# Heads of the grouped attention taken two at a time, and the first stacks made by selection matmuls

## The diff under test

Two heads are taken per pair of slots: a use named "max" or "exp" now holds two neighbouring PSUM banks (1024 columns), four matmuls fill it, and one maximum or exponential instruction reads it. Pairs for maxima are banks 0, 1 or 6, 7; for exponentials 2, 3 or 6, 7. The stacks of sequence 0 are no longer made by DMA: GpSimd builds selection matrices out of the identity, 32 matmuls pick and place the rows of `split` in PSUM, and VectorE and ScalarE copy them to `q_st` and `k_st` (step "e", in four parts). The other three sequences' stacks still come by DMA. The order of the first steps, the slots of the steps between the heads, and the places of the early dense items are all given anew, and the product with the values comes one slot earlier. GpSimd waits for the end of some of its own instructions. The core of the diff:

```diff
@@ -27,20 +27,32 @@
 LAG = 12
-PV_LAG = LAG + 2
+PV_LAG = LAG + 1

 NSTACK = 3
-M_STEPS = [("mT0", 8, 8), ("mT1", 16, 16)]
-C_STEPS = [("uT0", 30, 30), ("uT1", 31, 31), ("cT", 33, 33), ("wo", 35, 35), ("square", 36, 36), ("h2", 37, 37),
-           ("h2T", 40, 40), ("router", 42, 42)]
-ROUTE_STEPS = [("route_exp1", 42, 42), ("route_top", 44, 44), ("route_exp2", 44, 44), ("route_weights", 45, 45)]
-FIRST_STEPS = """f0 g0 xn0 f1 z0 q0 g1 s0 xn1 s1 p0 f2 q1 o0 p1 s2 g2 o1 s3 n0 p2 xn2 h0 o2 k0 p3 t0
-                 q2 o3 s4 n1 w0 f3 s5 h1 p4 k1""".split()
-MIXED_STEPS = {0: "g3 o4", 1: "p5 xn3", 2: "o5", 3: "q3 n2", 4: "s6", 5: "s7", 6: "h2", 7: "p6 w1", 8: "k2 o6 m0", 9: "p7",
-               10: "o7", 11: "n3 m1", 13: "h3", 15: "k3 m2 m3", 18: "m4", 27: "c3", 31: "w2", 42: "m5 m6 m7 m8", 47: "w3"}
-BANKS = {"turn": (0, 1, 6), "proj": (2, 3, 7), "sum": (4, 5), "misc": (4, 5)}
-EARLY_AT = {47: 1, 62: 1}
-EARLY_FROM, EARLY_EVERY = 64, 2
+SEQ_STEPS = {
+    0: [("mT0", 11, 11), ("mT1", 14, 15), ("uT0", 30, 31), ("uT1", 30, 31), ("cT", 33, 33),
+        ("wo", 34, 36), ("square", 35, 37), ("h2", 38, 40), ("h2T", 42, 42), ("router", 55, 56)],
+    1: [("mT0", 6, 8), ("mT1", 15, 16), ("uT0", 31, 31), ("uT1", 31, 31), ("cT", 32, 33),
+        ("wo", 35, 36), ("square", 36, 36), ("h2", 36, 40), ("h2T", 43, 43), ("router", 46, 46),
+        ("route_exp1", 47, 48), ("route_top", 47, 51), ("route_exp2", 53, 53),
+        ("route_weights", 49, 56)],
+    2: [("mT0", 10, 11), ("mT1", 15, 15), ("uT0", 31, 32), ("uT1", 34, 34), ("cT", 34, 36),
+        ("wo", 39, 39), ("square", 40, 43), ("h2", 46, 48), ("h2T", 55, 60), ("router", 57, 61)],
+    3: [("mT0", 8, 8), ("mT1", 15, 15), ("uT0", 37, 38), ("uT1", 39, 42), ("cT", 48, 49),
+        ("wo", 52, 53), ("square", 54, 55), ("h2", 59, 59), ("h2T", 59, 59), ("router", 64, 64),
+        ("route_exp1", 69, 73), ("route_top", 69, 80), ("route_exp2", 76, 82),
+        ("route_weights", 91, 94)],
+}
+FIRST_STEPS = """f0 g0 xn0 q0 f1 s0 g1 f2 xn1 z0 s1 g2 p0 q1 xn2 p1 s2 o0 o1 p2 q2 s3 o2 s4 p3 j0 p4 t0 n0 h0 f3
+                 o3 k0 s5 g3 n1 e0 xn3 m0 h1""".split()
+MIXED_STEPS = {1: "e1", 3: "k1 p5 e2", 5: "e3 o4 o5 q3", 6: "n2", 7: "s6 w0 m1 s7", 9: "p6 p7", 10: "h2 k2 o6",
+               11: "o7", 16: "n3", 17: "m2", 21: "h3", 22: "k3", 30: "w1", 32: "m3", 38: "m4", 41: "c3 m5 m6 w2",
+               43: "m7", 53: "m8", 54: "w3", 56: "i0", 71: "i0", 74: "i0", 93: "i0", 97: "i0", 98: "i0",
+               101: "i0", 128: "i0 i0", 129: "i0", 130: "i0", 138: "i0"}
+BANKS = {"turn": ((0,), (1,), (6,)), "proj": ((2,), (3,), (7,)), "sum": ((4,), (5,)), "misc": ((4,), (5,)),
+         "max": ((0, 1), (6, 7)), "exp": ((2, 3), (6, 7)), "gate": ((0,), (1,), (6,)), "up": ((2,), (3,), (7,))}
+ITEMS = []
 WARM = 11
...
@@ -48,11 +60,16 @@

-    place, taken, count = {}, {}, {}
+
+    place, taken, count, last = {}, {}, {}, {}
     for n, (kind, use) in enumerate(uses):
-        bank = min(kinds[kind], key=lambda i: taken.get(i, i - 8))
-        place[use] = (bank, count.get(bank, 0))
-        taken[bank], count[bank] = n, count.get(bank, 0) + 1
+        banks = min(kinds[kind], key=lambda choice: max(taken.get(i, i - 8) for i in choice))
+        before = {last[i][0]: last[i][1] for i in sorted(banks, key=lambda i: last[i][1] if i in last else 0) if i in last}
+        head = banks[0]
+        place[use] = (banks, count.get(head, 0), sorted(before.items()))
+        count[head] = count.get(head, 0) + 1
+        for i in banks:
+            taken[i], last[i] = n, (head, count[head])
     return place
...
@@ -108,11 +124,12 @@
         order.append(("a", i))
-        order += [step_of(text) for text in MIXED_STEPS.get(i, "").split()]
-        if i in EARLY_AT or i >= EARLY_FROM and (i - EARLY_FROM) % EARLY_EVERY == 0:
+        for text in MIXED_STEPS.get(i, "").split():
+            if text[0] != "i":
+                order.append(step_of(text))
+                continue
             order += item(begun)
-            if i <= last_exp:
-                tanh_items.append(begun)
+            tanh_items.append(begun)
             begun += 1
...
@@ -135,13 +152,15 @@
             uses.append(("proj", ("qk2", i)))
+        if stage == "e":
+            uses += [("misc", ("stq", i)), ("misc", ("stk", i))]
         if stage == "w":
...
         if stage == "a":
-            if i < NHEADS:
-                uses.append(("turn", ("max", i)))
-            if 0 <= i - LAG < NHEADS:
-                uses.append(("proj", ("exp", i - LAG)))
+            if i < NHEADS and i % 2 == 0:
+                uses.append(("max", ("max", i // 2)))
+            if 0 <= i - LAG < NHEADS and i % 2 == 0:
+                uses.append(("exp", ("exp", (i - LAG) // 2)))
             if 0 <= i - PV_LAG < NHEADS and (i - PV_LAG) % 4 == 3:
...
@@ -163,7 +181,8 @@

-        banks = [ctx.enter_context(nc.psum_tensor(f"bank{i}", [P, 512], F32)) for i in range(8)]
+        pairs = [ctx.enter_context(nc.psum_tensor(f"bank{2 * i}", [P, 1024], F32)) for i in range(4)]
+        banks = [pairs[i // 2][:, i % 2 * 512:(i % 2 + 1) * 512] for i in range(8)]
         filled = [sem(f"filled{i}") for i in range(8)]
...
@@ -223,6 +242,8 @@
         whi, wlo = sb("whi", [D, NEXP * 2 * FF], F32R), sb("wlo", [D, NEXP * 2 * FF], F32R)
+        sel_q, sel_k = (w[:, (NEXP - 3) * 2 * FF:(NEXP - 1) * 2 * FF].rearrange("p (c g m) -> p c g m", c=2, g=NG)
+                        for w in (whi, wlo))
         warm = whi[:, (NEXP - 1) * 2 * FF:]
...
@@ -246,29 +267,29 @@
         def b_of(use):
-            return banks[place[use][0]]
+            held = place[use][0]
+            return banks[held[0]] if len(held) == 1 else pairs[held[0] // 2][:]

...

-            bank, before = place[use]
-            if before:
-                eng.wait_ge(emptied[bank], before)
+            for head, releases in place[use][2]:
+                eng.wait_ge(emptied[head], releases)

...
@@ -321,7 +342,6 @@
                 copy_pads(sp, b)
-            stack(sp, 0, (0, 1))
             for b in range(1, NSTACK):
...
@@ -379,8 +402,21 @@

+            def select_rows():
+
+                step(nc.gpsimd.memset(sel_q.rearrange("p c g m -> p (c g m)").bitcast(F32), 0.0))
+                step(nc.gpsimd.memset(sel_k.rearrange("p c g m -> p (c g m)").bitcast(F32), 0.0))
+                heads = ident[:].rearrange("p (i d g) -> p i g d", i=2, d=DH)
+                for part in range(2):
+                    for i in range(2):
+                        one = heads[:, i].unsqueeze(2).broadcast_to([P, NG, 2, DH])
+                        rows_q = sel_q[:, part, :, 32 * i:32 * i + 32].rearrange("p g (a c d) -> p g a c d", a=2, c=2)
+                        nc.gpsimd.tensor_copy(rows_q[:, :, part], one).then_inc(sel_ready, 1)
+                        rows_k = sel_k[:, part, :, 32 * i:32 * i + 32].rearrange("p g (a c d) -> p g a c d", a=2, c=2)
+                        nc.gpsimd.tensor_copy(rows_k[:, :, :, part], one).then_inc(sel_ready, 1)
+
             def clear_maxima(b):
-                is_full(pool, ("exp", NH * (b - NSTACK + 1) - 1))
+                is_full(pool, ("exp", NH * (b - NSTACK + 1) // 2 - 1))
                 pool.wait_ge(w_split, 5)
...
@@ -392,15 +428,19 @@
+                if e == NEXP - 3:
+                    is_full(pool, ("stk", NQ - 1))
...
@@ -431,11 +473,13 @@
                 elif stage == "z":
-                    pool.wait_ge(norm1_out, 2)
-                    pool.wait_ge(xb_ready, 1)
+                    pool.wait_ge(norm1_out, 3)
+                    pool.wait_ge(xb_ready, 2)
                     clear_pads(i)
...
                     tables()
+                elif stage == "j":
+                    select_rows()
                 elif stage == "m":
...
@@ -496,9 +540,22 @@
                 if b >= 2:
-                    act.wait_ge(stacked[b - 2], 256)
+                    if b == 2:
+                        is_full(act, ("stk", NQ - 1))
+                    else:
+                        act.wait_ge(stacked[b - 2], 256)
                 nc.scalar.copy(split[:, b % 2, 0].rearrange("p q s -> p (q s)"),
                                b_of(("qk2", b))[:]).then_inc(hi_ready, 1)
+
+            def stack_keys(i):
+                gs = 2 * i
+                if i == 0:
+                    act.wait_ge(pads_ready, 1)
+                is_full(act, ("stk", i))
+                nc.scalar.copy(k_st[0:32, 0, gs:gs + 2, :].rearrange("p g s -> p (g s)"),
+                               b_of(("stk", i))[0:32]).then_inc(k_half, 1)
+                nc.scalar.copy(k_st[32:64, 0, NG + gs:NG + gs + 2, :].rearrange("p g s -> p (g s)"),
+                               b_of(("stk", i))[32:64]).then_inc(free(("stk", i)), 1)

...
@@ -550,12 +607,13 @@
                 n = slot - LAG
-                if 0 <= n < NHEADS:
-                    is_full(act, ("exp", n))
+                if 0 <= n < NHEADS and n % 2 == 0:
+                    use = ("exp", n // 2)
```

(127 more changed lines are left out.)

## The program it belongs to

```python
x = x + tanh(g_xattn[0]) * xattn(layernorm(x), ctx_768, Wq, bq, Wk, bk, Wv, bv)   # one head, 128 wide
x = x + tanh(g_ffn[0]) * ffn(layernorm(x), ...)

def ffn(X, ...):                       # B=4, S=256, d=128, N_HEADS=16, D_HEAD=8
    h = rmsnorm(X, norm1_w)
    q = (h @ wq).reshape(B, S, 16, 8)
    k = (h @ wk).reshape(B, S, 16, 8)
    v = (h @ wv).reshape(B, S, 16, 8)
    scores = einsum('bshd,bthd->bhst', q, k) / sqrt(8)
    attn = softmax(scores, axis=-1)
    X = X + einsum('bhst,bthd->bshd', attn, v).reshape(B, S, d) @ wo
    h2 = rmsnorm(X, norm2_w).reshape(B * S, d)
    probs = softmax(h2 @ router_w)     # 8 experts
    topw, topi = top_k(probs, 2)       # weights: softmax of the two values
    shared = swiglu(h2, sh_gate, sh_up, sh_down)                # d_ff = 256
    eout = einsum('etf,efd->etd', silu(h2 @ e_gate) * (h2 @ e_up), e_down)
    return X + shared + einsum('etd,te->td', eout, combine)
```

## Where the time went without the edit

| | before |
|---|---|
| median of 3 runs, us | 245.76 (245.37 to 247.09) |
| profiled execution, us | 245.03 |
| its span, us | 243.2 |
| TensorE (PE) busy, us | 198.6 (82%) |
| VectorE (DVE) busy, us | 155.4 (64%) |
| ScalarE (ACT) busy, us | 100.4 (41%) |
| GpSimd (POOL) busy, us | 46.1 (19%) |
| TensorE idle for the first stacks, us | 7.8 |
| mean granted TensorE clock, share of full | 0.921 |

### One profiled run, no edit

One profiled execution on the slowest core, in us unless ns is written; L12 is line 12 of the kernel. 1 busy time (PEld: TensorE's weight loads), 2 busy tenths in 40 slices (PEclk: granted clock), 3 DMA queues, 4 the chain that ended last, 5 costly groups with the idle time before them and its releaser, 6 DMA issues.

```text
span 243.2 us, 4326 instructions
## 1 busy us (share of the span) xinstructions
PE 198.6 (82%) x1543; PEld 172.0 (71%) x1543; DVE 155.4 (64%) x402; ACT 100.4 (41%) x199; POOL 46.1 (19%) x71
## 2 busy tenths in 40 slices
PE   7793875087582999889888589999999699999995
PEld 5461753075471876767767478887999699999994
DVE  2868363158758566576677865646778875565553
ACT  2753223000441578777578355562232322212220
POOL 3776011014004026312842000110011000000000
PEclk9999595559889599999999999999999979999999
DMA  5939435555305873577400000000000000000000
GB/s 153 280 83 170 71 56 64 64 64 64 37 24 67 98 114 89 66 95 125 131 1 1 3 0 0 3 0 4 0 24 0 0 3 22 4 0 26 0 0 24
DMA packets 10102, 12.34 MB, mean 51 GB/s; under 512 B 1088, under 2 KB 8128, under 8 KB 9888
## 3 DMA queue, kind: packets, MB, share of 16 engines
q1 hardware_dynamic: 10080, 12.05, 29.2%
HBM read 5.50 MB, written 0.52 MB: 25 GB/s over the span
## 4 chain that ended last, share of the span: by engine, by line
PE 55%; DVE 22%; issue 6%; DMA 5%; SPq 4%; ACT 4%; POOL 3%; DVEq 0%; POOLq 0%; ACTq 0%
PE bank L1034 11%; PE bank L1023 6%; PE bank L1022 6%; PE bank L1024 5%; PE bank L1005 5%; PE bank L979 5%; PE bank L990 5%; SPq L301 4%; DMA k_st<-split 4%; DVE mxs L781 4%; PE bank L888 3%; DVE y L657 3%; DVE early L791 2%; PE bank L905 2%; DVE early L798 1%
## 5 line engine op out<-in xcount | busy, mean ns | idle before, releaser
L781 DVE TENSOR_REDUCE mxs<-bank 128x2 f32<-128x512 f32 x64 | 42.0, 687 | 18.5 <-PE bank L979 18.1
L557 ACT ACTIVATE ep<-bank 128x512 f32<-128x512 f32 x64 | 37.0, 601 | 24.3 <-PE bank L990 23.7
L1022 PE MATMUL bank<-split,whi 128*128 128x256 f32 x144 | 43.4, 301 | 0.0
L1034 PE MATMUL bank<-down_s,early 128*128 128x128 f32 x288 | 39.2, 280 | 2.6 <-DVE early L798 2.5
L1023 PE MATMUL bank<-split,whi 128*128 128x256 f32 x144 | 40.8, 284 | 0.0
L1024 PE MATMUL bank<-split,wlo 128*128 128x256 f32 x144 | 40.5, 281 | 0.0
L979 PE MATMUL bank<-k_st,q_st 80*128 80x256 f32 x128 | 32.3, 337 | 9.2 <-DMA k_st<-split 7.8
L1034 PEld LDWEIGHTS bank<-down_s,early 128*128 128x128 f32 x288 | 35.8, 195 | 3.4 <-DVE early L798 2.9
L979 PEld LDWEIGHTS bank<-k_st,q_st 80*128 80x128 f32 x128 | 21.5, 207 | 16.0 <-issue 13.5
L1022 PEld LDWEIGHTS bank<-split,whi 128*128 128x128 f32 x144 | 27.6, 192 | 0.0
L1023 PEld LDWEIGHTS bank<-split,whi 128*128 128x128 f32 x144 | 27.5, 191 | 0.0
(11 more groups left out here) (135 smaller groups left out, 287.9 us busy)
## 6 DMA issues: line engine op xcount, KB each, us to landing
raw<-expert_w SPq DMA_DIRECT2D x9, 256.0 KB, 8.1
q_st<-split SPq DMA_DIRECT2D x32, 64.0 KB
k_st<-split SPq DMA_DIRECT2D x32, 64.0 KB
k_st<-k_st SPq DMA_DIRECT2D x6, 256.0 KB, 5.5
down_s<-expert_w SPq DMA_DIRECT2D x9, 128.0 KB, 8.0
early<-ctx_T SPq DMA_DIRECT2D x1, 672.0 KB, 8.0
xs<-x_tiles SPq DMA_DIRECT2D x2, 256.0 KB, 4.4
out_dram<-x SPq DMA_DIRECT2D x4, 128.0 KB, 1.8
```

Source lines behind the costliest of these rows:

```text
L557: nc.scalar.activation(ep[:, n % NEP].rearrange("p t s -> p (t s)"), b_of(("exp", n))[:], ACT.Exp, scale=SCALE_H).then_inc(free(("exp", n) ...
L781: nc.vector.tensor_reduce(mxs[:, half % 2, :, 64 + h:65 + h], b_of(("max", n))[:].rearrange("p (t s) -> p t s", t=TB), AX_X, ALU.max).then ...
L1022: pe.matmul(bank, whi[:, fs], h2hi[:, hs], start=True, stop=False)
L1034: last = pe.matmul(b_of(("down", n))[:, j * D:(j + 1) * D], act_t[:, n % 2, f * L + j * P:f * L + (j + 1) * P], down_s[:, f, e * D:(e + 1) ...
```

## On the chip

Change in run time: -5.4%.

The changed kernel took 234.49 us (median of 4 runs, 231.38 to 238.04) against 246.29 us for the kernel before (4 runs, 245.37 to 247.09). The ratio is 0.946, 95% interval 0.9405 to 0.9514: 11.8 us less. Run once more beside the experiments it took 233.72 us, ratio 0.9453 (0.9381 to 0.9525). Some executions of a kernel come out in a slower state, at a lower granted clock; medians here are over all runs, ratios and their intervals over the others alone, so that a ratio is not the quotient of the medians beside it.

A forecast was written before the change was run, and what follows sets the result against it. The prediction took TensorE to bound most of the kernel, with slack at the start of the per-head attention. Its terms, 8 - 1 + 3 + 3 = 13 us of gain, gave 233 us, range 225 to 243 us.

The forecast's parts named there:

- The closing stretch: End of the kernel, where TensorE is busy 40.21 of 43 us; claimed that nothing in the change touches it.
- The first score matmuls: Start of per-head attention: from 49.84 to about 37 us, 13 us earlier, about 8 us left after other work.
- The second sequence's stacks: Still made by DMA, and the order may wait for them; 1 us taken off the gain.
- The paired instructions: Attention maxima and exponentials, 64 to 32 of each: some 4.5 us saved on each of VectorE and ScalarE, 3 us counted.
- The clock and "the new placing of the steps": Higher clock where TensorE no longer idles, and the steps' new places, may together give 3 us.
- The strongest way to a slower kernel: Attention pairs leave three buffers, fewer dense items fill gaps: 0.5 us lost per pair, 16 us, 249 us; slower by over 1%: 0.07.

## Looking back

### Why the prediction was right, and which of its steps were not

The gain of 11.8 us has one main cause: two long waits of TensorE in the first third of the kernel are gone, and each needed its own part of the change. The new order (with the places of the early dense items and the shorter lag) took away nearly all of the 11.7 us of waiting for the rows that VectorE and GpSimd normalise ahead of the query and key projections (1.4 us were left with the new order alone) and 4.3 of 4.8 us of waiting for ScalarE's copies; other waits grew, and it was worth 7.0 us by itself. Which of its places did it was not taken apart. The selection matmuls took away the wait for the DMA-made stacks, 13.2 us long in the new order, and were worth 7.8 us on top of it with single banks (238.29 to 230.45 us, on two chips between which the kernel before differs by 1.2 us) and 7.4 us with pairs (241.89 to 234.49 us). The pairs gave some 2 to 4 us of it back.

Point by point. The forecast was 233 us, 13 us less, and 11.8 us came.

- The closing stretch would not change: so it was, TensorE is busy 28.87 of the last 32 us (40.21 of the last 43 before).
- The first score matmuls would come at about 37 us in place of 49.84 us, worth 8 us after the selection work and the work that had filled the wait: they came at 35.19 us, and in the new order the selection matmuls were worth 7.4 to 7.8 us. This step held. What it did not say is that it holds only in the new order: selection matmuls alone, in the order of before, gave 1.7 us. There the DMA wait of 7.8 us went, but 3.9 us of TensorE's busy time and waits of 3.9 and 1.5 us for the new copies came.
- The second sequence's stacks, still made by DMA, would cost 1 us: no wait for them is in the trace after. The term is nought.
- The paired instructions were to save some 4.5 us on each of VectorE and ScalarE, 3 us of it in the time. The first half was sized too large. By the instructions' durations the saving is 4.8 and 5.7 us, but neighbours overlap: the busy time of these instructions fell by 3.2 us on VectorE and 4.2 us on ScalarE, and against single ones two in a row the joining saves only 1.9 and 1.8 us. The step from there to the time failed in its sign. With one bank and one instruction per head, all else as after, the kernel took 230.45 us against 234.49 us; at like clocks the pairs cost 2 to 4 us. Neither engine bounds the kernel, so their shorter sum is worth little, while a pair of banks is released only when both heads are read. In the traces TensorE is idle 28.9 us with pairs (29.9 us in a second one) and 25.7 us (230.7 - 205.0, at a granted clock of 0.918) with single banks. Some of the 3.2 us are waits of score matmuls for an exponential to release its banks (1.6 us in three waits, none with single banks), while the waits for maxima are no longer than with single banks (2.5 us against 3.4 us). That the held pairs cost the time is argued, as the rest lies in small pieces that were not taken apart.
- The clock and "the new placing of the steps" were to give 3 us: this term was sized too small, as the order alone gave 7.0 us. Its main part was in the list of waits of the kernel before all along, as the longest row: 11.7 us for the normalised rows. The prediction looked only at the DMA wait.
- The strongest way to a slower kernel, 0.5 us lost on each of 32 pairs, 249 us: in the old order more than that is lost. Pairs alone took 267.71 us, and with the selection matmuls 266.48 us against 243.66 us with single banks, one head at a time. So the new order decided the outcome. Why pairs are slow in the old one stays open. That kernel also takes the heads two at a time, in slots laid out for one at a time, and no kernel did this with single banks in the old order; a step behind two single exponentials stands at least as long (1.11 us) as one behind a joined exponential (1.02 us). Of the 13.1 us by which TensorE's waits grew, 7.6 us are waits for ScalarE: the transposes behind its copies stand 1.38 us in place of 0.95 us, another step 1.47 us in place of 0.57 us. The early dense items in the slow stretch are not the cause (with four early items in place of seventeen the kernel took 271.98 us). The lower clock, 0.897 in place of 0.937, goes with the rest.

So the total was right in part by luck: a gain that was missed, 4 us more from the order, made up for a loss of 2 to 4 us that was taken for a gain of 3 us.

A wait at the head of TensorE's queue holds all matmuls behind it. The Trainium skill says it on the page "TensorE: Matmul & The Clock Gate", section "Step-by-step: what each phase is for": only weight loads are pulled ahead, the matmuls "stay in program order". The trace agrees: in the kernel with the new order alone no matmul ran in the 13.2 us of its wait.

### What to carry to other kernels

Read the list of the bounding engine's waits from the top, and price every long row before a change is forecast by one of them. What replaces a wait has waits of its own: here the selection matmuls needed copies by other engines, and paid little (1.7 us) until the new order, where the wait that they replace was 13.2 us long and no wait for these copies is in the trace (7.4 to 7.8 us). Before instructions are joined to save their fixed part, look at how two of them run in a row: here 1.28 us and 1.11 us for two against 1.23 us and 1.02 us for one of double width, so that there was little to save. An order of steps that fits one head at a time need not fit two (here 21 us): a small step that the bounding engine waits for belongs where this engine has other work until the step is done. A change of several parts is judged by taking each out of the finished kernel: the best kernel measured here, 230.45 us, is the change without its pairs.

### What the runs showed of the hardware

- The granted TensorE clock differed from run to run of one kernel on the same chip, and the time with it. The changed kernel ran from 230.30 us at 0.955 to 236.05 us at 0.927 on one chip, and with single banks from 225.16 us at 0.975 to 232.57 us at 0.918. The granted clock is a mean over the span between the levels of 1.2 and 2.4 GHz. The kernel before stayed within 244.96 to 247.27 us at 0.895 to 0.921 in seven runs. A difference of 3 us between such kernels needs runs at like clocks.
- Idle time and a lower clock came together. In the old order, with the selection matmuls, 1575 matmuls took 202.5 us with single banks and 212.2 us with pairs, where TensorE was idle 52.0 us in place of 39.5 us and the mean clock 0.897 in place of 0.937.
- A maximum over 1024 columns of PSUM, two banks in one instruction, took 1223 ns, and an exponential 1024 ns: crossing from one bank to the next showed no cost of its own beside 687 and 601 ns for 512 columns. Two of 512 columns in a row took 1.28 us and 1.11 us together, less than twice the one, as their recorded durations overlap.
